# A depthwise 7x7 convolution on TensorE: eight 64x32 tiles in two halves instead of full-array products with zero blocks

**Trace summary.** The page is one execution under the profiler, slowest core; times in us unless marked ns, Lnnn a source line. Parts: engine busy times, 40 slices in busy tenths (PEclk is TensorE's granted clock), DMA queues, the critical chain, the costliest instruction groups (busy, mean ns, idle before and its releaser), DMA issues.

```text
span 3643.4 us, 59408 instructions
## 1 busy us (share of the span) xinstructions
PE 3373.7 (93%) x17536; PEld 1296.0 (36%) x17536; DVE 2850.1 (78%) x5621; ACT 2653.2 (73%) x6432; POOL 2523.9 (69%) x4147
## 2 busy tenths in 40 slices
PE   1699999999999999999999999999999999999996
PEld 1333333333333333333333333333333333333332
DVE  5887888888888788888888888788888888766664
ACT  0577777777778777777777778777777777778775
POOL 0377776777677677776777677677777777677776
PEclk9999999999999999999999999999999999999998
DMA  9899999999999999999999999999999999977775
GB/s 294 245 252 266 257 260 262 260 259 262 261 256 260 263 255 269 255 260 261 261 260 260 261 261 262 260 254 267 255 260 263 257 265 258 261 199 185 191 185 128
DMA packets 324840, 912.08 MB, mean 250 GB/s; under 512 B 59782, under 2 KB 96646, under 8 KB 324503
## 3 DMA queue, kind: packets, MB, share of 16 engines
q1 hardware_dynamic: 318260, 902.52, 90.5%
q10 hardware_dynamic: 6259, 5.77, 0.7%
HBM read 639.63 MB, written 268.44 MB: 249 GB/s over the span
## 4 chain that ended last, share of the span: by engine, by line
POOL 55%; DVE 19%; ACT 12%; PE 7%; issue 4%; POOLq 0%
POOL v L391 27%; POOL xf L389 7%; POOL xf L388 7%; DVE ot L860 7%; ACT xq L644 7%; POOL xf L386 7%; PE ps_conv L493 5%; DVE vr L841 2%; ACT v L615 2%; DVE bias L850 1%; DVE s L821 1%; PE ps_conv L498 1%; POOL ex L374 1%; DVE s L827 1%; DVE sc L847 1%
## 5 line engine op out<-in xcount | busy, mean ns | idle before, releaser
L493 PE MATMUL ps_conv<-s,wm 128*128 128x512 f32 x4096 | 1918.9, 612 | 80.1 <-DVE s L828 76.2
L391 POOL TENSOR_TENSOR v<-v,xf 128x1024 f32<-128x1024 f32 x512 | 1207.2, 2358 | 41.5
L493 PEld LDWEIGHTS ps_conv<-s,wm 128*128 128x128 f32 x4096 | 749.1, 193 | 1116.6 <-issue 902.4
L615 ACT ACTIVATE v<-ps_conv,c 128x512 f32<-128x512 f32 x1024 | 704.3, 688 | 600.2 <-PE ps_conv L498 578.4
L860 DVE STREAM_TRANSPOSE ot<-v 128x1024 f32<-128x1024 f32 x512 | 633.2, 1237 | 506.8 <-POOL v L391 506.6
L386 POOL CAST xf<-xq 128x512 f32<-128x512 int8 x512 | 313.6, 612 | 888.4 <-ACT xq L644 888.0
L644 ACT ACTIVATE xq<-ps_x,bias,sc 128x1024 int8<-128x1024 f32 x512 | 619.3, 1210 | 245.7 <-DVE bias L850 241.5
L623 ACT ACTIVATE squares<-ps_conv,c 128x512 bf16<-128x512 f32 x1024 | 693.5, 688 | 0.0
L735 DVE BATCH_NORM_STATS2 st<-xs 128x6 f32<-128x512 f32 x968 | 602.5, 664 | 28.7 <-DMA xs<-in_x 28.4
L821 DVE STREAM_TRANSPOSE s<-xt 128x992 f32<-128x992 f32 x512 | 610.0, 1191 | 8.1 <-PE ps_conv L498 7.5
L519 PE MATMUL ps_x<-v,dct 64*64 64x512 f32 x4096 | 558.7, 615 | 49.0 <-ACT xq L644 49.0
(11 more groups left out here) (117 smaller groups left out, 2097.6 us busy)
## 6 DMA issues: line engine op xcount, KB each, us to landing
out<-ot SPq DMA_DIRECT2D x1024, 256.0 KB, 6.8
xt<-in_x SPq DMA_DIRECT2D x1016, 256.0 KB, 4.9
xs<-in_x SPq DMA_DIRECT2D x242, 1024.0 KB, 8.6
ht<-in_x SPq DMA_DIRECT2D x504, 120.0 KB, 8.6
ht<-in_x SPq DMA_DIRECT2D x504, 60.0 KB, 8.7
ot<-in_x SPq DMA_DIRECT2D x14, 1024.0 KB, 8.4
ht<-in_x SPq DMA_DIRECT2D x756, 4.0 KB
ht<-in_x SPq DMA_DIRECT2D x378, 8.0 KB
```

The source lines that it names most:

```text
L391: nc.gpsimd.tensor_tensor(v[i % 4][:, :, :], v[i % 4][:, :, :], xf[:, :, :], ALU.add)\
L493: pe.matmul(to, w[:, c + ch, P * s:P * (s + 1)], s0[par][:, s:NCB + s, lane], start=(s == 0), stop=False, skip_group_check=True)
L615: nc.scalar.activation(v[k % 4][:, ch, :], ps_conv[k % 2][:, ch, :], ACT.Identity, bias=c0[:, at:at + 1], accum_out=sums[:, 0, k % 2, ch:c ...
```

**Old kernel.**

- time, median of 3 runs: 3648.17 us (3645.9 to 3650.12)
- profiled execution: its time, its span: 3645.53 us, 3643.4 us
- granted TensorE clock: 0.988
- TensorE busy: 3373.7 us (93%), 17536 products
- VectorE busy: 2850.1 us (78%)
- ScalarE busy: 2653.2 us (73%)
- GpSimd busy: 2523.9 us (69%)
- moved by DMA: 912.08 MB, mean 250 GB/s

**Computes.**

```python
# x: (16, 64, 256, 256) float32
pooled  = mean of _gn(x) over h, w                       # one number per image and channel
weights = sigmoid(gelu(pooled @ w1 + b1) @ w2 + b2)      # (16*64, 1, 7, 7): a kernel per image and channel
x = x + conv_depthwise(reflect_pad(_gn(x), 3), weights)  # each of the 1024 planes with its own 7x7 kernel
X = D @ (8x8 blocks of _gn(x)) @ D.T                     # DCT of 8x8 blocks
x = x + clip(round(X / q_table), -128, 127)
# _gn: group norm over 32 groups of 2 channels each
```

**Patch.** The full products are cut into 64x32 blocks and the blocks that hold only zeros (output rows 96 to 127 from input rows 0 to 63, and output rows 0 to 31 from input rows 64 to 127, since a tap reaches three rows at most) are left out. The halo blocks sit in those two places. In a half of a conv the upper 64 input rows work for one channel and the lower 64 for the other, and in the second half they exchange; each half has 14 products in the 8 places of the array. The weights' job goes between the halves. The halo rows are placed so that an end always lies in the same half of the partitions, which also changes the loads of the halo (9 edge loads per four groups become 6). ScalarE now waits for the whole conv before it reads either channel.

```diff
--- before.py
+++ after.py
@@ -81,17 +81,16 @@
                 if 0 <= row < 16:
                     for c in range(8):
                         shift[56 * part + 8 * dy + c, orow, 8 * row + c] = bf
-    shifth = np.zeros((KG, 4, 2, P), np.uint16)
+    shifth = np.zeros((KG, 4, P), np.uint16)
     for slot in range(4):
-        for ch in range(2):
-            for end in range(2):
-                orow = 12 * end + slot
-                for q in range(2):
-                    for r, row in enumerate(HALO_ROWS[end][q]):
-                        if row is not None and 0 <= row - orow + PAD < TAPS:
-                            for c in range(16):
-                                at = 64 * (ch ^ end) + 32 * q + 16 * r + c
-                                shifth[16 * (row - orow + PAD) + c, slot, ch, at] = bf
+        for end in range(2):
+            orow = 12 * end + slot
+            for q in range(2):
+                for r, row in enumerate(HALO_ROWS[end][q]):
+                    if row is not None and 0 <= row - orow + PAD < TAPS:
+                        for c in range(16):
+                            at = 64 * (1 - end) + 32 * q + 16 * r + c
+                            shifth[16 * (row - orow + PAD) + c, slot, at] = bf
     i, k = np.arange(8), np.arange(8)[:, None]
     d = np.cos(np.pi * (2 * i + 1) * k / 16) * np.where(k == 0, np.sqrt(1 / 8), np.sqrt(2 / 8))
     dct = np.zeros((P, 64), np.float32)
@@ -146,7 +145,7 @@
         sel = sb("sel", [P, 16 * KG], BF16)
         selh = sb("selh", [P, 2 * 8 * KG], BF16)
         shift = sb("shift", [KG, 16 * P], BF16)
-        shifth = sb("shifth", [KG, 4 * 2 * P], BF16)
+        shifth = sb("shifth", [KG, 4 * P], BF16)
         dct = sb("dct", [P, 64])
         cols = sb("cols", [P, 2 + HID])
         invq = sb("invq", [P, 64])
@@ -197,6 +196,7 @@
         stat_read = sem("stat_read")
         e_ready = sem("e_ready")
         s_ready = sem("s_ready")
+        half_done = sem("half_done")
         conv_done = sem("conv_done")
         v_ready = sem("v_ready")
         x_done = sem("x_done")
@@ -273,25 +273,20 @@
                 for q in range(2):
                     first = H * ch + STRIP - PAD + 2 * q
                     top = src[:, first:first + 15 * STRIP, :].rearrange("d (a r) w -> a d (r w)", r=STRIP)
-                    at = 64 * ch + 32 * q + 16 * ch + 1
+                    at = 64 + 32 * q + 16 * ch + 1
                     engine.dma_start(ht[par][at:at + 15, :, 0:(2 - q) * W], top[:, :, 0:(2 - q) * W]).then_inc(h_in[par], 16)
                     first = H * ch + STRIP
                     low = src[:, first:first + 15 * STRIP, :].rearrange("d (a r) w -> a d (r w)", r=STRIP)
-                    at = 64 - 64 * ch + 32 * q + 16 * ch
+                    at = 32 * q + 16 * ch
                     engine.dma_start(ht[par][at:at + 15, :, 0:(2 - q) * W], low[:, :, 2 * q * W:(q + 2) * W])\
                       .then_inc(h_in[par], 16)
 
         def load_edges(engine, m, par):
             by_row = x_pair[4 * m:4 * m + 4, :, :].rearrange("d (c h) w -> h c d w", h=H)
-            for row, at, r in ((3, 0, 0), (2, 0, 1), (1, 32, 0)):
-                engine.dma_start(ht[par][at:at + 81:80, :, r * W:(r + 1) * W], by_row[row]).then_inc(edge_in[par], 16)
-            for row, q, r in ((254, 0, 0), (253, 0, 1), (252, 1, 0)):
-                for ch in range(2):
-                    at = 64 - 64 * ch + 32 * q + 16 * ch + 15
-                    engine.dma_start(ht[par][at:at + 1, :, r * W:(r + 1) * W], by_row[row, ch:ch + 1])\
-                      .then_inc(edge_in[par], 16)
-
-        NX, NHALO, NEDGE, NOUT = 4, 8, 9, 4
+            for row, at, r in ((3, 64, 0), (2, 64, 1), (1, 96, 0), (254, 15, 0), (253, 15, 1), (252, 47, 0)):
+                engine.dma_start(ht[par][at:at + 17:16, :, r * W:(r + 1) * W], by_row[row]).then_inc(edge_in[par], 16)
+
+        NX, NHALO, NEDGE, NOUT = 4, 8, 6, 4
         PARAMS = 4
         CONSTS = 6 + 1
         SETS = 14
@@ -419,7 +414,7 @@
 
         @block.tensor
         def _(pe):
-            pe.sem_inc(conv_done, 2 * OFF)
+            pe.sem_inc(conv_done, OFF)
             pe.sem_inc(x_done, 2 * OFF)
             pe.sem_inc(gmom_product, OFF)
             pe.wait_ge(consts_set, SETS)
@@ -470,36 +465,46 @@
 
             def halo_weights(m, chunk, job):
                 pe.wait_ge(gen_read, max(bank_read(job), 1 + min(job, 7)))
-                to = bank(job).rearrange("p (g k s o) -> p k s g o", k=2, s=4, o=8)
+                to = bank(job).rearrange("p (c s o) -> p s c o", s=4, o=8)
                 at = m % 2 * (3 * 8 * C)
                 for slot in range(4):
-                    for ch in range(2):
-                        lhs = shifth[:, (2 * slot + ch) * P:(2 * slot + ch + 1) * P]
-                        for part in range(3):
-                            rhs = gh[:, at + part * 8 * C:at + (part + 1) * 8 * C]\
-                                .rearrange("p (c o) -> p c o", o=8)[:, 16 * chunk + ch:16 * chunk + 16:2, :]
-                            last = pe.matmul(to[:, ch, slot, :, :], lhs, rhs, start=(part == 0), stop=(part == 2))
+                    lhs = shifth[:, slot * P:(slot + 1) * P]
+                    for part in range(3):
+                        rhs = gh[:, at + part * 8 * C:at + (part + 1) * 8 * C].rearrange("p (c o) -> p c o", o=8)
+                        last = pe.matmul(to[:, slot, :, :], lhs, rhs[:, 16 * chunk:16 * chunk + 16, :],
+                                         start=(part == 0), stop=(part == 2))
                 last.then_inc(gen_done, 1)
 
-            def conv(i, k):
+            def conv(i, k, turn):
                 par, c = k % 2, 2 * (k % CHUNK)
                 w, hw = wm[k // CHUNK % 2], wh[k // CHUNK % 2]
-                pe.wait_ge(s_ready, n(i))
-                pe.wait_ge(sq_done, n(i - 2))
-                for ch in range(2):
-                    lane = slice(16 * ch, 16 * ch + 16)
-                    to = ps_conv[par][:, ch, :]
-                    for s in range(2):
-                        pe.matmul(to, w[:, c + ch, P * s:P * (s + 1)], s0[par][:, s:NCB + s, lane], start=(s == 0), stop=False,
-                                  skip_group_check=True)
-                for end in range(2):
-                    for ch in range(2):
-                        rows, to = 64 * (ch ^ end), 96 * end
-                        last = pe.matmul(ps_conv[par][to:to + 32, ch, :], hw[rows:rows + 64, c + ch, :],
-                                         s1[par][rows:rows + 64, :, 16 * ch:16 * ch + 16], start=False, stop=True,
-                                         skip_group_check=True)
-                        if end == 1:
-                            last.then_inc(conv_done, 1)
+                if turn == 0:
+                    pe.wait_ge(s_ready, n(i))
+                    pe.wait_ge(sq_done, n(i - 2))
+                else:
+                    pe.wait_ge(half_done, i + 1)
+                def tile(ch, half, m, lhs, rhs, first):
+
+                    return pe.matmul(ps_conv[par][32 * m:32 * m + 32, ch, :], lhs[64 * half:64 * half + 64, :],
+                                     rhs[64 * half:64 * half + 64, :, 16 * ch:16 * ch + 16], start=first, stop=True,
+                                     skip_group_check=True)
+
+                def inside(s, ch, half, m, first=False):
+                    at = P * s + 32 * m
+                    return tile(ch, half, m, w[:, c + ch, at:at + 32], s0[par][:, s:NCB + s, :], first)
+
+                def halo(ch, end, first=False):
+                    return tile(ch, 1 - end, 3 * end, hw[:, c + ch, :], s1[par][:, :, :], first)
+
+
+                for s in range(2):
+                    for m in range(3):
+                        inside(s, turn, 0, m, first=(turn == 0 and s == 0))
+                        last = inside(s, 1 - turn, 1, m + 1, first=(turn == 0 and s == 0))
+                    if s == 0:
+                        halo(turn, 1, first=(turn == 0))
+                        halo(1 - turn, 0, first=(turn == 0))
+                last.then_inc(conv_done if turn else half_done, 1)
 
             def group_moments(e, b, parts):
                 pe.wait_ge(sq_done, n(2 * e + 1))
@@ -532,9 +537,10 @@
                     else:
                         select(b + 1, STAGE_A[k], job)
                     job += 1
-                conv(i, k)
+                conv(i, k, 0)
                 if ahead or k < PS - CHUNK:
                     weights(m, chunk, k % CHUNK, job)
+                conv(i, k, 1)
                 if k % 2 == 0 and i > 1:
                     group_moments(i // 2 - 1, b + 1, PE_MLP.get(k // 2, ()) if ahead else ())
                 if i > 1:
@@ -606,7 +612,7 @@
 
             def read_conv(b, k, ch):
                 i, sums = PS * b + k, mom[k // 2 % 2]
-                act.wait_ge(conv_done, cn(i, ch))
+                act.wait_ge(conv_done, n(i))
                 if ch == 0:
```

(2 more changed lines are left out.)

**After the run.** Slower: a run takes 8.3% more time than it did.

The changed kernel takes 3951.03 us (3947.63 to 3952.45) against 3648.17: a ratio of 1.083, 95% interval 1.080 to 1.085. It is slower by 303 us, outside the range of the prediction and on its other side. The profiled execution has a span of 3950.4 us at a mean granted clock of 0.94 (before 0.988).

The account below looks back on a forecast made before the run. TensorE was taken as the bound: per 32 steps, 17 us gained, about 16 lost to the late copy, some 2 given back, net 3 to 4, near 55 us over 16 batches: 3590 us, range 3430 to 3750.

Parts of the forecast that it names:

- The mechanism of the wait: Between the conv's halves: weights' job and second half must follow ScalarE's late bank copy, in 11 steps of 32.
- a loss of 1.9 us: Late-copy steps: copy end 1808.38 plus 0.6 and 1.9 puts conv done near 1810.9, not 1808.98; 7 steps lose this.
- 6.7: ScalarE's copy of the weights' bank: its end was put at 1808.38, 6.7 us after ScalarE began that step.
- the loss was put at 16 us: The 11 steps first filling the bank with halo or selected taps: 7 lose 1.9 us and 4 lose 0.8, about 16.
- TensorE is the bound: Steady part: TensorE is busy for 93% of the span and goes from conv to conv almost without a gap.
- 0.8 us less of conv: Conv on TensorE: two halves of about 1.9 us make 3.8 us against 4.61, 0.8 us less in a plain step.
- 17 us in the 21 steps: Plain steps, 21 of an image's 32: each gains 0.8 us from the shorter conv, 17 us together.
- the 2 us that shorter waits for the bias were to give back: Sum over 32 steps: shorter waits for bias return some 2 us, for a net gain of about 3 to 4.
- The prediction's strongest objection: Tiles sharing rows don't run eight at a time: at four some 4850 us, at six near 3700; slower overall had 0.31.

**Why the prediction was wrong.**

**The main cause.** The prediction was 3590 us, faster; the kernel took 3951. What makes it slower is the weights' job between the halves. The bank that the job writes must first be read by ScalarE, and in 11 steps of 32 that copy is the last thing of ScalarE's previous step. TensorE then waits in mid conv, ScalarE waits for the second half, and neither can do other work. With the job put back behind the second half and nothing else changed the kernel takes 3668 us, which takes back 283 of the 303 us; with the job moved into the conv of the old kernel, that one goes from 3646 to 3891 us.

**The mechanism of the wait was foreseen, its size was not.** The prediction named this wait and added 0.6 us of weights and 1.9 us of second half to the end of the copy. For the 7 steps with selected taps that holds: they take 7.5 us when ScalarE's step before is a short one and 8.8 to 9.3 when it also has the deviation chain (variance and standard deviation, in every second step), against 7.4 and 9.2 by that sum (means from the starts of ScalarE's reads of the conv). For the 4 steps with halo weights it put a loss of 1.9 us; they lose 3.7 (7.18 to 10.89). In one of them TensorE stands still for 3.26 us, and after that the granted clock is 0.50 to 0.59 instead of 1.00, so that weights and second half take 1.6 us more; and ScalarE's copy comes 7.2 us after the start of its step, not 6.7. Per image (32 steps) the loss was put at 16 us and measures 24.1.

**The step that failed: "TensorE is the bound".** From a TensorE that was 93% busy and ran from conv to conv almost without a gap, the prediction took that 0.8 us less of conv is 0.8 us less of step, 17 us in the 21 steps of an image without an extra job. The conv did become shorter, from 4.61 to 3.91 us without the job inside. But these steps gained 0.2 us, 4.1 us per image, about as much as with the old conv and the job inside it (6.59 us), and with the job behind they gained nothing (6.87 against 6.77 us). In the sum of an image this step is the larger miss: 13 us of gain that did not come, against 8 us more loss; the 2 us that shorter waits for the bias were to give back had no row behind them. The pace is set by a ring beside TensorE: bias, quantize (1.2 us), GpSimd's casts and add (4.4), its copies of the planes' edge columns (1.2), casts and add (4.3), VectorE's transpose back (1.25), then the next bias, 13.4 us for two steps where the measured mean was 13.65. TensorE, at 13.2 us of busy time for two steps, was nearly as long, and in some stretches without a gap, so it looked like the bound; but a quicker conv shortens only one of two paths of about the same length.

That the ring binds shows in the traces: no two steps of images 2 to 15, counted from one GpSimd add to the second next, are shorter than 13.34 us, with the old conv and with the new one. It was shown by shortening the ring, too: with seven of the eight edge copies left out, 1.0 us, that shortest time is 12.35 us, and the kernel with the job behind falls from 3668 to 3574 us. In the last image the whole 1.0 us is gained (13.36 to 12.37 us for two steps); in the images before only 0.3 us of it on the mean (13.72 to 13.42). There the loads are waited for instead (216.4 us in front of the statistics against 42.4), with the transfers at 94.7% of the span; that these waits took the rest is read from the page and not shown by a run.

The profile before had said so: in the chain that ended last TensorE has 7% and GpSimd 55%. The busy share was read instead. The Trainium skill, "Perfetto Trace Analysis", section Identifying the Most-Contended Engine, says that matmul busy time is not a good measure of how close a kernel is to the roofline, since the instructions are pipelined, and names the share of the peak rate and the busy share of the weight loads in its place. The latter was 36% here, which agrees: with 312 us less matmul busy time the kernel was not faster.

**What was right.** The prediction's strongest objection, that tiles on the same rows don't run eight at a time, didn't come true: eight products take 0.88 us, as long as one whole product did (0.90).

**What stays open.** With the job behind the second half the kernel is still 0.6% slower than before. By the starts of GpSimd's adds most of that lies in two of the 16 pairs of steps of an image (14.17 to 14.65 and 14.17 to 14.80 us); which new wait it is wasn't tried. That the transfers are the next bound is read from the waits and the chain, and no run took transfers away.

**What to carry to other kernels.**

Ahead of pricing a quicker stage, read whether the chain of waits goes through it at all: an engine at 93% can stand beside the ring that sets the pace, and then its saving turns into waits. The shortest time between two passes of one instruction of the loop helps to find such a ring: it stayed at 13.34 us whatever the conv took. When a job is moved ahead of work that used to hide its wait, look up when its buffer comes free in the longest steps, and ask who else stands still behind it: here the late copy held up TensorE, and TensorE in turn held up the engine that was late. A copy moved into an idle gap brings its own waits along; on an engine that works in order they then stand in front of what follows.

**What the runs showed of the hardware.**

Eight float32 products of 64x32 by 512 on the eight places of the array run side by side: 0.88 us for eight of them, four on either half of the rows, where a full product took 0.90; the four halo products of the kernel before took 1.00 us. The Trainium skill, "TensorEngine Tiling (Array Packing)", section Key Properties, says that different tiles can load weights and multiply in parallel; for the products this trace agrees, with the 0.88 us.

A standstill in mid conv costs more than its length: these are the stretches of the changed kernel around the one of 3.26 us (the stretch and its length, the busy time of TensorE's products, its weight loads, VectorE, ScalarE and GpSimd, the granted clock, DMA share, GB/s).

```profile
1813.20:1815.10 1.90, 1.90 (x30) 0.45 (x28) 0.63 (x1) 1.87 (x6) 1.24 (x1) 1.00 1.00 222
1815.10:1818.40 3.30, 0.04 (x6) 0.02 (x2) 2.99 (x12) 1.89 (x4) 0.49 (x1) 0.99 1.03 303
1818.40:1819.40 1.00, 1.00 (x12) 0.47 (x16) 0.97 (x3) 0.00 (x0) 0.89 (x3) 0.50 1.10 193
1819.40:1822.30 2.90, 2.90 (x29) 0.59 (x28) 1.67 (x4) 0.00 (x0) 2.82 (x3) 0.59 1.04 268
1822.40:1827.60 5.20, 5.20 (x74) 1.42 (x68) 5.05 (x8) 4.37 (x10) 2.92 (x11) 1.00 0.57 182
```

Through the idle stretch the granted clock is 0.99, the full level (2.4 GHz); when work comes back it is 0.50, half of it (1.2 GHz), and in the last stretch it is 1.00 again. Over the whole run, TensorE is busy 118 us longer than with the job behind the second half (3179.9 against 3061.6), with the same products.
